# Where the layer norm's epsilon is added in every second block: on POOL before the power, or on ACT with the squared means

**Profile.** The page is one execution under the profiler, slowest core; times in us unless marked ns, Lnnn a source line. Parts: engine busy times, 40 slices in busy tenths (PEclk is TensorE's granted clock), DMA queues, the critical chain, the costliest instruction groups (busy, mean ns, idle before and its releaser), DMA issues.

```text
span 1374.6 us, 33233 instructions
## 1 busy us (share of the span) xinstructions
PE 1205.8 (88%) x10912; PEld 868.6 (63%) x10913; DVE 1009.6 (73%) x1934; ACT 769.8 (56%) x1533; POOL 1133.5 (82%) x1245
## 2 busy tenths in 40 slices
PE   0778888787788789589999999999999999999998
PEld 0777777776777678455555555555555555555556
DVE  8433343333333337889999999999999999999996
ACT  4100000000000003879999999999999999999982
POOL 4777777777777774599999999999999999999996
PEclk9955555555555558799999999999999999999999
DMA  8333333333333330000000000000000000000003
GB/s 242 107 105 106 106 106 107 106 107 105 108 104 108 104 107 25 1 2 2 0 0 0 0 0 0 0 0 0 0 0 0 0 0 0 0 0 0 0 1 95
DMA packets 24244, 63.64 MB, mean 46 GB/s; under 512 B 7561, under 2 KB 9268, under 8 KB 24150
## 3 DMA queue, kind: packets, MB, share of 16 engines
q0 software_dynamic: 18816, 51.41, 13.1%
q1 hardware_dynamic: 4894, 10.72, 2.6%
q10 hardware_dynamic: 442, 0.65, 0.2%
HBM read 56.33 MB, written 6.41 MB: 46 GB/s over the span
## 4 chain that ended last, share of the span: by engine, by line
PE 56%; POOL 17%; issue 14%; ACT 5%; DVE 4%; DMA 2%; DVEq 2%; POOLq 0%; ACTq 0%
PE ps L976 26%; POOL gath L383 11%; PE ps L892 11%; PE ps L837 8%; PE ps L1017 7%; ACT numT L523 4%; POOL rstep L430 3%; PE ps L906 2%; PE ps L992 1%; PE ps L942 1%; POOL x_sb L406 1%; DVEq L703 1%; DMA gath<-ln_scratch,idx 1%; DMA x_sb<-in_x_dram 1%; POOL vstep L422 1%
## 5 line engine op out<-in xcount | busy, mean ns | idle before, releaser
L383 POOL DMA_INDIRECT gath<-ln_scratch,idx x392 | 371.6, 948 | 125.7 <-issue 119.6
L892 PE MATMUL ps<-onehot,gath 128*128 128x64 f32 x1568 | 338.2, 402 | 92.6 <-DVE onehot L683 70.8
L892 PEld LDWEIGHTS ps<-onehot,gath 128*128 128x128 f32 x1568 | 329.9, 314 | 111.2 <-DVE onehot L683 80.9
L435 POOL TENSOR_TENSOR gath<-work,iota_f 128x896 f16<-128x896 f32 x210 | 398.4, 1897 | 1.0 <-DVE iota_f L805 1.0
L976 PE MATMUL ps<-iota_f,w 128*128 128x448 f16 x1624 | 376.1, 354 | 0.0
L511 ACT ACTIVATE gath<-ps,bcol 128x448 f32<-128x448 f32 x406 | 254.1, 626 | 75.1 <-PE ps L976 75.0
L486 ACT COPY lnT<-ps 128x224 f32<-128x224 f32 x28 | 9.7, 346 | 455.3 <-PE ps L837 455.3
L523 ACT ACTIVATE numT<-gath,bcol 128x448 f32<-128x448 f32 x406 | 246.7, 657 | 0.0
L430 POOL TENSOR_TENSOR rstep<-vstep,mhalf 128x4 f32<-128x4 f32 x210 | 212.2, 1011 | 29.2 <-POOL vstep L422 19.9
L976 PEld LDWEIGHTS ps<-iota_f,w 128*128 128x128 f16 x1624 | 159.5, 98 | 114.9 <-issue 2.2
L793 DVE TENSOR_TENSOR work<-numT,ps 128x896 f32<-128x896 f32 x210 | 224.9, 1071 | 4.0 <-PE ps L837 4.0
(11 more groups left out here) (125 smaller groups left out, 1049.4 us busy)
## 6 DMA issues: line engine op xcount, KB each, us to landing
gath<-ln_scratch,idx POOLq DMA_INDIRECT x392, 2.8
ln_scratch<-work SPq DMA_DIRECT2D x7, 448.0 KB, 6.0
x_sb<-in_x_dram SPq DMA_DIRECT2D x7, 384.0 KB, 7.5
out_dram<-x_sb SPq DMA_DIRECT2D x7, 384.0 KB
x_sb<-in_x_dram ACTq DMA_DIRECT2D x7, 60.0 KB, 8.3
out_dram<-x_sb SPq DMA_DIRECT2D x7, 60.0 KB
w_raw<-in_L_gnn_W_self_dram SPq DMA_DIRECT2D x1, 256.0 KB, 11.4
w_raw<-in_L_gnn_W_neigh_dram SPq DMA_DIRECT2D x1, 256.0 KB, 11.6
```

Of the source, the lines that this page charges most:

```text
L383: nc.gpsimd.indirect_dma_start(out=gath[:, r, :], out_offset=None, in_=ln1_dram[:, :], in_offset=bass.IndirectOffsetOnAxis(ap=idx[:, r:r + ...
L435: nc.gpsimd.tensor_tensor(loT[:, g, :, :], hnT[:, g, :, :], hiT[:, g, :, :], ALU.subtract).then_inc(s_lo, 1)
L892: mm = nc.tensor.matmul(psB[:, j % 2, c * W:(c + 1) * W], rows, onehot[:, j % 2, h, :], start=(h == 0), stop=(h == 1))
```

**Timings so far.**

| | before |
|---|---|
| median of 3 runs | 1377.58 us (1376.52 to 1378.41) |
| profiled execution: own time | 1376.39 us |
| profiled execution: span | 1374.6 us |
| PE busy | 1205.8 us (88%) |
| POOL busy | 1133.5 us (82%) |
| DVE busy | 1009.6 us (73%) |
| ACT busy | 769.8 us (56%) |
| chain that ended last, by engine | PE 56%, POOL 17%, issue 14%, ACT 5%, DVE 4% |

**Task.**

```python
def _layernorm(x, w, bias):
    mu = jnp.mean(x, axis=-1, keepdims=True)
    var = jnp.mean(jnp.square(x - mu), axis=-1, keepdims=True)
    return (x - mu) * jax.lax.rsqrt(var + EPS) * w + bias      # EPS = 1e-5

def step(h, _):
    h = h + 0.01 * jnp.tanh(h)
    h = h * jax.nn.sigmoid(h)
    h = _layernorm(h, ln_w, ln_b)
    h = jnp.einsum('bsc,dc->bsd', h, W) + b
    return (h, None)

x = x + gnn(layernorm(x), edges, edge_weight, W_self, W_neigh, bias)   # 3125 rows, 256 channels, 50000 edges
x = x + scan(step, layernorm(x), length=30)
```

**Patch.** For even blocks ACT makes the squared mean, waits for its own operation, and adds -epsilon to the four columns with a second operation; POOL subtracts the result from the mean square, which gives the variance with epsilon. POOL's addition is gone, and with it its wait on itself; in odd blocks the semaphore increment that stood in the same place is gone too.

```diff
-        eps4 = sb("eps4", [128, GT])
+        neg_eps = sb("neg_eps", [128, 1])
...
-        s_ve = sem("variances_with_epsilon")
+        s_m0 = sem("mean_squares_without_epsilon")
...
-            nc.gpsimd.memset(eps4[:], LN_EPS).then_inc(s_eps, 1)
+            nc.gpsimd.memset(neg_eps[:], -LN_EPS).then_inc(s_eps, 1)
...
                 wait_block(pool, s_v, q, b)
-                if adds_squares(i - b):
-                    pool.sem_inc(s_ve, 1)
-                else:
-                    nc.gpsimd.tensor_tensor(vstep[:, r, :], vstep[:, r, :], eps4[:, :], ALU.add).then_inc(s_ve, 1)
-                    wait_block(pool, s_ve, q, b)
                 wait_block(pool, s_fac, q, b + 2)
...
-            def square_means(q, b, r):
+            def square_means(q, i, b, r):
                 wait_block(act, s_sumT, q, b)
                 wait_block(act, s_v, q, b + 2)
-                nc.scalar.activation(mean2[:, r, :], stats_of(r, 0), ACT.Square).then_inc(s_m2, 1)
+                if adds_squares(i - b):
+                    nc.scalar.activation(mean2[:, r, :], stats_of(r, 0), ACT.Square).then_inc(s_m2, 1)
+                else:
+                    nc.scalar.activation(mean2[:, r, :], stats_of(r, 0), ACT.Square).then_inc(s_m0, 1)
+                    if isinstance(q, int):
+                        act.wait_ge(s_m0, (q - b) // 2 + 1)
+                    else:
+                        act.wait_ge(s_m0, q // 2 + (1 - b // 2))
+                    nc.scalar.activation(mean2[:, r, :], mean2[:, r, :], ACT.Identity, bias=neg_eps[:, 0:1]).then_inc(s_m2, 1)
...
-                    square_means(q, 2, (i - 2) % 2)
+                    square_means(q, i, 2, (i - 2) % 2)
```

**Predicted.** TensorE, nearly always busy, and its short stall for POOL's power in pair slots were taken to set the end. Some 4.5 us from the increment, less 1 us, left 3.5 us and 1374.0 us, range 1368.0 to 1382.0 us.

**Outcome.** New time over old: 0.9961, so close to no change.

| | before | after |
|---|---|---|
| median of 10 runs each | 1376.65 us (1374.61 to 1378.43) | 1372.11 us (1369.62 to 1373.98) |
| ratio, 95% interval | | 0.9961 [0.9953, 0.9969] |
| span of the profiled execution | 1374.6 us | 1370.3 us |

What follows compares the result with a forecast made beforehand.

Steps and rivals of the forecast that it cites:

- Where the time could be won: In pair slots TensorE waits for POOL's power, 29 waits, 6.4 us in 500; all 45 slots give at most about 10 us.
- The increment's price: Between variance and power in odd blocks: taking the increment out gives about 0.1 us times 45 pair slots, some 4.5 us.
- POOL's addition replaced at equal length: Even slot ahead of the pair slot: ACT's second operation, 0.28 to 0.35 us, replaces POOL's 0.28; power within 0.1 us.
- ACT's room: ACT waits 0.36 us for the product before the second tanh, which should absorb the extra four-column operation of 0.19 us.
- The way to a slower kernel: ACT's extra operation costs 0.55 us, passes its 0.36 us room, delays power and silus about 0.2 us: 1382 us.
- The deduction of 1 us: Taken off the 4.5 us gain for a slightly later power in the even slot ahead of the pair slot, leaving 3.5.

**Why the prediction was right, and what in it was off.**

The main cause: a bare semaphore increment on POOL, which carried no data, stood between the variance and its power in odd blocks. In the pair slots (three of 14, in which POOL first adds two silu halves), TensorE waits for that power, and the increment made POOL start it 0.10 to 0.11 us later. With the increment alone taken out of the kernel before, and POOL's epsilon addition left in place, the ratio was 0.9964, against 0.9961 for the whole change. With the increment put back into the changed kernel in the pair slots alone, the ratio was 0.9991. The move of epsilon to ACT, which the change is named for, gains and costs nothing that can be seen in the steady loop (12 loop bodies of 14 slots, from the variance of block 27 to that of block 195, in the profiled executions): 614.43 us with it, 614.51 with POOL's addition kept and the increment gone, 618.21 in the kernel before.

- **Where the time could be won: right.** The prediction named TensorE's short stall for POOL's power in the pair slots, 6.4 us per 500 before. After, half of it is left: 3.2 us over as many slots, though the list of waits, which leaves out the short ones, shows 1.6. PE is busy 496.68 of the 500 us where it had been 493.61, 3.1 us more.
- **The increment's price: right.** The prediction took 0.1 us from the gap between variance and power (0.18 us in odd slots, against 0.07 ahead of the power in even ones) and multiplied it by 45. From start to start that gap fell from 0.38 to 0.27 us in the pair slot shown, and the steady loop fell by 0.105 us per pair slot: 45 times that is 4.7 us; the medians differ by 4.5. Put back in the pair slots only, the increment took most of the gain away (ratio 0.9991); put back in the four other odd slots only, it took nothing (0.9954).
- **POOL's addition replaced at equal length: right.** The prediction had the variance of even blocks start 0.28 to 0.35 us later, and the power within 0.1 us of its old place. In the even slot ahead of the pair slot shown, the variance started 0.70 us behind that slot's product before and 1.04 us after; the power 1.26 and 1.32.
- **ACT's room: right, though the operation was put too short.** The prediction set the extra operation against 0.36 us that ACT waited for the product before the second tanh. The new operation itself takes 0.30 us, not the 0.19 that the prediction took over from the first one, but it overlaps its neighbours: from the square of the means to the next operation ACT now takes 0.43 us where it took 0.18, so 0.25 us are added. ACT's timeline after shows both tanhs in one row (the L506 x2):

```profile
1006.66 0.20 ACT L541 ACTIVATE mean<-stats 128x4 f32<-128x4 f32 x1
1006.89 0.30 ACT L546 ACTIVATE mean<-mean,neg_eps 128x4 f32<-128x4 f32 x1
1007.09 0.53 ACT L530 ACTIVATE ps<-numT 128x448 f32<-128x448 f32 x1
1007.56 0.56 ACT L531 ACTIVATE gath<-numT 128x448 f32<-128x448 f32 x1
1008.03 1.37 ACT L506 ACTIVATE gath<-ps,bcol 128x448 f32<-128x448 f32 x2
1009.30 1.22 ACT L518 ACTIVATE numT<-gath,bcol 128x448 f32<-128x448 f32 x2
```

  A wait is left inside that row, too short to be marked. From 1008.7 us on, the timeline has the second tanh alone:

```profile
1008.77 0.63 ACT L506 ACTIVATE gath<-ps,bcol 128x448 f32<-128x448 f32 x1
```

  The first, of about 0.62 us, ended at 1008.65, so ACT waited 0.12 us; over 29 pair slots this wait is 0.12 to 0.13 us, where it was 0.36 before. The silus of the pair slot began 0.55 us ahead of its product before (1010.47 to 1011.02) and 0.56 us after (1009.30 to 1009.86): nothing was passed on. The way to a slower kernel, an extra operation of 0.55 us, therefore did not come about.
- **The deduction of 1 us: the term that was off; it is 0.** The prediction charged a slightly later power in the even slot just ahead to the pair slot. The power did come 0.06 us later, but the pair addition kept its start, 0.79 us behind the product. ACT's silus, not POOL, release it: it starts 0.13 to 0.14 us behind the end of the second silu in all 29 pair slots from 800 to 1300 us, before and after. With epsilon left out of the even blocks of the changed kernel, POOL was idle 0.50 us ahead of that addition instead of 0.17 and started it at the same 0.79. So 3.5 us were forecast where the gap alone had given 4.5 and the steady loop shows 4.7: 1374.0 us from 1377.58, against 1372.11 from 1376.65 measured.

Open: the time outside the steady loop, with one profiled execution of each kernel. From the first variance to that of block 27 it is 109.51 us before, 108.15 after and 108.82 with the increment alone gone; from block 195 to the last one 57.83, 56.56 and 57.32. These stretches hold the other nine pair slots, which at 0.105 us each make 0.9 of the 2.6 us lost there from before to after; whether the relief of POOL gives the rest is not settled, though the two other kernels with neither POOL's addition nor the increment in pair slots lie near the kernel after (108.15 and 108.23, 55.89 and 56.68). The first variance itself, behind the gather part, comes 2.2 us later after (573.47 us against 571.28); why was not found. So it is partly luck that 45 times 0.105 us lies so near the difference of the medians: what the ends gained and what the first part lost nearly cancel.

The Trainium skill, in "ScalarE: Activation LUTs", section "What ACT_TABLE_LOAD costs", gives an activation with immediate scale and bias 186 ns and 0.833 ns for each element, and about 93 ns more for each operand read from a column of a tile. For four elements that makes, as an estimate by that page, 189 and 282 ns; the trace agrees within 6%, with 195 ns for the square of the means and 297 ns for the operation that reads its bias from a column.

**What to carry to other kernels.**

Instructions that only keep a counter in step (an increment for a branch that has nothing to do) are no part of an engine's busy time in the profile, but here one took about 0.10 us where it stood: look for them between two dependent operations of a stalled chain, and let the other branch count by two instead, as the kernel with the increment alone gone did. When a change moves work between engines, ask first which engine releases the stalled operation; here POOL's 20 us were not on that path, while 0.1 us in each of 45 slots was. Read the same slot of both traces against one fixed event, the start of its product: offsets that agree clear a step, and the first that differs is where to look. Add up short waits from the timeline: the list of waits showed 1.6 us where 3.2 were left.

**What the runs showed of the hardware that was not expected.**

- An increment without an operation, on POOL between variance and power, has an entry of 0.02 us on POOL's queue, and 0.12 us of issue follow it before the wait behind it; the same place without it takes 0.02 us of issue.
- The operation with a bias column is 102 ns longer than the square on the same four columns (297 against 195 ns), yet ACT lost only 0.25 us of its order to it and to the wait between them, since the neighbours overlap.
- With the increment back in the pair slots of the changed kernel, the 12 bodies took 0.9 us more than the kernel before. In one pair slot of the three the gap from variance to power was 0.46 us in the median, against 0.38 in the other two and in the kernel before, which is 0.08 us for each of 12 bodies, about the difference. Why that slot pays more was not tried.
